# A transformer layer on one core: TensorE's work is ordered so that a change of matmul kind is held back further

## The diff under test

The mark by which the planner chooses gets another 0.4 us (`STAY`) for a TensorE piece that changes the kind of matmul; the modelled start stays as it was. The offsets `START`, `WANTED` and `SOONER` are replaced by another set, with `SOONER` naming more pieces. Pieces, their instructions, and the banks and slots that there are do not change; order and placement do.

```diff
@@ -97,15 +97,15 @@
 LAG = {PE: 0.2, ACTE: 0.1, DVE: 0.1, POOL: 0.15, SP: 2.0}
 LANDS = {"gather": 2.8, "ids": 8.0, "rows": 4.0, "store.norm": 3.1}
 
-START = {"first": (-35.8, 12.7, 0.4, -48.6), "qkv": (-24.0, -40.8, 90.2, 271.0), "self": (-90.2, -6.3, 28.9, 12.5), "cross": (-22.6, -33.7, 16.5, 28.1), "mlp": (51.5, 70.9, 23.1, -65.9)}
-WANTED = {"product": 144.2, "bias": 63.1, "ones": 84.7, "masks": 212.9, "positions": 99.0, "trig": 165.1, "parts": 308.2, "experts": 0, "rank": 153.2, "turns": 72.2, "ids": 33.2, "rows": 161.1}
-
-SOONER = {"p2s": 6.0, "p1c": 6.0, "hT.out0": 9.0, "unheadc": -13.0, "cctxT.out": -15.0, "nmc": 16.0, "k.out": -17.0, "p1s": -22.0, "cctxT": 24.0, "hT": 25.0, "qk": -35.0, "v.out": -35.0, "nT.out": -38.0, "silu": 39.0, "nT": -44.0, "gate.add": 45.0, "pvs": 46.0, "am": -47.0, "cdense": 49.0, "tanh": -65.0, "sels": 67.0, "pT": 69.0, "ckv": 70.0, "splitc": 74.0, "miT": 75.0, "cdense.out": 76.0, "nms.out": 80.0, "qT": -82.0, "up": 89.0, "unheads": 92.0, "down": 95.0, "norm1": 110.0, "dense": -121.0, "cv.out": -155.0, "turn": 292.0}
+START = {"first": (-74.2, -8.4, -3.0, -188.6), "qkv": (11.6, 63.3, 155.1, 213.7), "self": (-53.9, -3.3, 22.1, 23.5), "cross": (-29.1, -43.2, 10.0, 30.2), "mlp": (40.0, 103.3, 60.2, 55.5)}
+WANTED = {"product": 141.8, "bias": 6.9, "ones": 87.1, "masks": 254.7, "positions": 131.6, "trig": 147.5, "parts": 437.0, "experts": 22.4, "rank": 148.6, "turns": 42.3, "ids": 55.5, "rows": 200.0}
+
+SOONER = {"unheadc": 68.0, "p1s": -32.0, "nT": -169.0, "ckv": 91.0, "splitc": 100.0, "miT": 76.0, "qT": -115.0, "up": 90.0, "down": 184.0, "norm1": 82.0, "rotate": 58.0, "gather": -115.0, "v": -10.0, "norm2": 88.0, "cdense": 47.0, "square3": -26.0, "ciT.out": -78.0, "cctxT.out": 12.0, "pT.out": 39.0, "am": 43.0, "miT.out": 50.0, "tanh": -60.0, "ciT": -92.0, "dense": 18.0, "hT.out0": 3.0, "cq.out": 107.0, "pT": 129.0, "am.out": 25.0, "kT": -69.0, "maxc": 32.0, "cv.out": 76.0, "down.out": -81.0, "k.out": 25.0, "square2": -41.0, "store.norm": -32.0, "pvs": 22.0, "scatter": 27.0, "cctxT": 24.0, "y.out": 10.0, "hc.out": -49.0, "p2c": 7.0, "nT.out": 5.0, "nms": -36.0, "exps": -26.0, "hs.out": 44.0, "rstd1": -18.0, "rstd3": -149.0, "turn": 35.0, "square0": 51.0, "expc": 32.0, "nmc": 15.0, "s0.max": 5.0, "splits": 31.0, "pvc": 21.0, "hT.out1": -27.0, "ck.out": -34.0, "square1": -78.0, "scale0": -4.0, "gate.tanh": 9.0, "rstd0": 18.0, "cctx.out": 2.0, "sels": -70.0, "y": -21.0, "dense.out": -29.0, "norm3": 12.0, "qk": -2.0, "q.out": -24.0, "gate.add": 50.0, "cq": -6.0, "maxs": -62.0, "s0.norm": -19.0, "ctx.out": 25.0}
 PULL = 0.005
 EXPS = ("p2s", "p2c")
 
 KINDS = {**dict.fromkeys(("p1s", "p2s", "p1c", "p2c"), 32), **dict.fromkeys(("pvs", "pvc"), 1)}
-CHANGE = 0.2
+CHANGE, STAY = 0.2, 0.4
 LOADED = {"in": (5.0, 8.0, 11.0, 15.0), "x": (10.0, 17.0, 21.0, 22.0), "bias": 8.5, "sorting": 8.5, "mask": 14.0, "gate": 9.0, "qkv": 20.0, "late": 25.0, "mlp": 36.0}
 
 
@@ -314,7 +314,7 @@
                 continue
             change = CHANGE if w["engine"] == PE and KINDS.get(key[0]) != kind else 0.0
             start = max(at, clock[w["engine"]] + change, got[1], min(slot_free.values()) if w["slot"] else 0.0)
-            mark = (start + PULL * rank[key], rank[key], key)
+            mark = (start + PULL * rank[key] + (STAY if change else 0.0), rank[key], key)
             if best is None or mark < best[0]:
                 best = (mark, key, start, got[0])
         assert best, "no piece of work can begin"
```

## The computation

```python
x = _L0_xattn_ref(x, ctx_1024, W_mem, W_gate, b_gate, norm_w)   # y, scores, softmax, gate, rmsnorm
...
x = rms_norm(hidden_states, ln_in_w)
mixed = jnp.where(vm, x @ v_qkv, x @ l_qkv)          # vm picks an expert for each token
q, k = apply_rotary(q, k, position_ids, l)
ctx = sdpa(q, k, v, causal=True)                      # 16 heads of 16
attn_out = jnp.where(vm, ctx @ v_dense, ctx @ l_dense)
hidden_states = residual + attn_out
cq = heads(ci @ cq_w, NH, CHD)                        # 16 heads of 8
ckv = encoder_outputs @ ckv_w
cctx = sdpa(cq, ck, cv, causal=False)
hidden_states = hidden_states + cctx @ cdense_w
v_out = jax.nn.silu(mi @ v_gate) * (mi @ v_up) @ v_down
l_out = jax.nn.silu(mi @ l_gate) * (mi @ l_up) @ l_down
hidden_states = hidden_states + jnp.where(vm, v_out, l_out)
```

## Where the time went without the edit

| | |
|---|---|
| time, median of 3 runs | 316.2 us (315.53 to 316.65) |
| profiled execution: time, span | 315.53 us, 313.8 us |
| mean granted TensorE clock | 0.994 |
| TensorE busy | 294.8 us, 94% of the span, 2628 matmuls |
| TensorE weight loads busy | 200.5 us |
| VectorE busy | 178.3 us, 57% |
| ScalarE busy | 122.7 us, 39% |
| GpSimd busy | 76.0 us, 24% |
| TensorE's share of the chain that ended last | 76% |

### One profiled run, no edit

The page is one execution under the profiler, slowest core; times in us unless marked ns, Lnnn a source line. Parts: engine busy times, 40 slices in busy tenths (PEclk is TensorE's granted clock), DMA queues, the critical chain, the costliest instruction groups (busy, mean ns, idle before and its releaser), DMA issues.

```text
span 313.8 us, 6434 instructions
## 1 busy us (share of the span) xinstructions
PE 294.8 (94%) x2628; PEld 200.5 (64%) x2628; DVE 178.3 (57%) x328; ACT 122.7 (39%) x249; POOL 76.0 (24%) x104
## 2 busy tenths in 40 slices
PE   7799999999998999999999898999999999999993
PEld 3588844864776556565675464776566667876682
DVE  0569979779146777545857618843872136324431
ACT  2245251320553465175354574368127613122110
POOL 5002488301520533040010034040012111530013
PEclk9899999999999999999999999999999999999999
DMA  7999500100000000000000011012002201220001
GB/s 266 343 398 428 222 1 0 3 2 1 2 2 2 0 3 2 0 2 2 2 0 2 2 37 65 16 57 69 0 17 70 69 17 67 69 83 2 0 3 48
DMA packets 9707, 18.61 MB, mean 59 GB/s; under 512 B 2766, under 2 KB 6351, under 8 KB 9296
## 3 DMA queue, kind: packets, MB, share of 16 engines
q1 hardware_dynamic: 7088, 13.84, 11.6%
q0 software_dynamic: 1408, 3.15, 3.3%
q10 hardware_dynamic: 1184, 1.23, 1.3%
HBM read 15.33 MB, written 3.29 MB: 59 GB/s over the span
## 4 chain that ended last, share of the span: by engine, by line
PE 76%; DVE 8%; ACT 4%; issue 3%; DMA 3%; POOL 3%; SPq 1%; POOLq 0%; DVEq 0%
PE wide L1064 68%; PE wide L1100 3%; ACT probs L733 3%; DMA near<-in_near 3%; DVE mx L924 2%; PE wide L1268 2%; POOL token_at L603 2%; DVE mx L919 2%; PE wide L1395 2%; SPq L529 1%; DVE home L888 1%; PE wide L1219 1%; POOL rstd L595 1%; PE wide L1374 1%; ACT near L748 0%
## 5 line engine op out<-in xcount | busy, mean ns | idle before, releaser
L733 ACT ACTIVATE probs<-wide 128x1024 f32<-128x1024 f32 x56 | 54.6, 1024 | 26.6 <-PE wide L1064 26.6
L924 DVE TENSOR_REDUCE mx<-wide 128x4 f32<-128x1024 f32 x32 | 37.7, 1218 | 12.3 <-PE wide L1064 12.1
L1064 PE MATMUL wide<-qkv,TVL 128*128 128x512 f32 (+1 forms) x128 | 43.4, 488 | 0.4 <-DVE mx L919 0.3
L1064 PE MATMUL wide<-w_up,home 128*128 x128 | 40.2, 456 | 0.9 <-issue 0.7
L1064 PE MATMUL wide<-home,near 32*128 32x256 f32 (+2 forms) x528 | 39.6, 372 | 1.5 <-ACT home L767 0.8
L919 DVE TENSOR_REDUCE mx<-wide 128x4 f32<-128x1024 f32 (+1 forms) x24 | 28.2, 1218 | 18.2 <-PE wide L1064 18.2
L1064 PEld LDWEIGHTS wide<-qkv,TVL 128*128 128x128 f32 x128 | 23.5, 190 | 14.6 <-issue 13.0
L1064 PE MATMUL wide<-near,home 32*128 32x512 f32 (+1 forms) x256 | 31.0, 569 | 0.5 <-ACT near L710 0.4
L1064 PEld LDWEIGHTS wide<-home,near 32*128 32x128 f32 (+1 forms) x528 | 23.4, 185 | 12.6 <-issue 4.5
L1064 PEld LDWEIGHTS wide<-w_up,home 128*128 128x128 f32 x128 | 23.1, 190 | 11.8 <-issue 2.1
L629 POOL TENSOR_SCALAR_AFFINE_SELECT probs<-probs 128x512 f32<-128x512 f32 (+1 forms) x24 | 19.3, 814 | 46.5 <-ACT probs L733 46.5
(11 more groups left out here) (154 smaller groups left out, 417.6 us busy)
## 6 DMA issues: line engine op xcount, KB each, us to landing
w_up<-in_up SPq DMA_DIRECT2D x2, 1380.0 KB, 16.9
near<-in_near SPq DMA_DIRECT2D x4, 384.0 KB, 7.1
qkv<-in_qkv SPq DMA_DIRECT2D x2, 768.0 KB, 13.2
w_down<-in_down SPq DMA_DIRECT2D x1, 1536.0 KB, 22.2
X<-in_x SPq DMA_DIRECT2D x4, 256.0 KB, 11.8
x_rows<-X SPq DMA_DIRECT2D x4, 256.0 KB, 2.4
x_rows<-home SPq DMA_DIRECT2D x4, 256.0 KB, 2.1
norm_w<-in_norm_w SPq DMA_DIRECT2D x1, 512.0 KB, 9.5
```

What stands on the lines that cost most here:

```text
L733: act.activation(probs[slot][:], wide[place[scores, b, u // 2][u % 2 * 2] // 2][:], ACT.Exp).then_inc(done[name].sem, 1)
L924: dve.tensor_reduce(mx[:, b, n, 2 * hf:2 * hf + 2, 2 * ip:2 * ip + 2], wide[place["p1c", b, u // 2][u % 2 * 2] // 2][:].rearrange("p (j h ...
L1064: return nc.tensor.matmul(out, lhsT, rhs, start=start, stop=stop, skip_group_check=True, **kw)
```

## Forecast, written ahead of the run

TensorE was taken to bound the kernel, busy 294.83 of 314 us, with about 10.3 us of gaps to win. The sum was 316.2 - 3.5 + 1.2, about 313.9; it predicted 314.0 us, range 309.5 to 319.5.

## On the chip

Slower: a run takes 0.51% more time than it did.

The changed kernel took 317.87 us (median of 8 runs, 317.19 to 318.85) and the kernel before 316.23 us (8 runs, 315.53 to 317.06): 1.0051 times as long, with a 95% interval of 1.0038 to 1.0064. It is slower by 1.6 us. The two profiled executions took 318.04 and 315.53 us, with spans of 315.7 and 313.8 us.

The account below looks back on a forecast made before the run.

Parts of the forecast that it names:

- the price of a change: TensorE gaps where the matmul kind changes around scores, 0.16 to 0.35 us each, read as the change's cost.
- 15 gaps of 0.2 to 0.3 us: In the attention, perhaps a third of the kind changes go as scores pair up, taking 3 to 4 us off.
- The count: On TensorE, perhaps a third of the changes of matmul kind go, about 15 gaps.
- the first 20 us: Inputs still landing; 3.7 us of TensorE's 19.2 us not busy lie here, which the change can hardly touch.
- a risk to the scores: New offsets and longer score runs: TensorE waits for VectorE's maxima some twelve times by 0.4 us, about 320 us; slower 0.32.
- waits of longer runs of scores: Two score pieces in a row fill all eight banks; TensorE may stand up to 0.4 us, 1 to 1.5 us in all.
- 3.5 and 1.2: In the attention, 3.5 us gained from fewer kind changes and 1.2 us lost to TensorE standing in longer score runs.

## Looking back

### Why the prediction was wrong

**The outcome and its cause.** A gain of 2 us was forecast and the kernel became 1.6 us slower. From the piece that waits for the last input to TensorE's end it took 292.22 us in place of 290.78. With the old order ahead of the first scores and the new one behind, this stretch took 291.50 us; with the new order up to the first projection and the old one behind, 291.53 us. So about half of the loss, 0.7 us, is the new order ahead of the scores, where no kind of matmul changes, and half is the new order of the attention and the MLP. There longer waits took more than fewer changes gave: from the first scores to its end TensorE is busy 1.6 us less, about what 16 changes fewer (69 for 85) are worth at the 0.11 us each measured below, and idle 2.5 us more. (That is 0.9 us net and not 0.7; one piece of transposes, about 0.5 us, has moved behind the first scores in the new order.)

**The step that failed: the price of a change.** The prediction read the idle time in front of pieces that follow scores, 0.16 to 0.35 us, as the cost of changing the kind of matmul, and took 15 gaps of 0.2 to 0.3 us off. The count was right and the price was not. With a small whole-array matmul put between each of 21 pairs of score pieces, which adds 42 changes, the kernel before took 317.52 us; with a small matmul of 32 rows at the same places it took 316.33 us. That is 1.2 us for 42 changes, 0.03 us each. In TensorE's own time it is more, 4.5 us or 0.11 us each, but 3.3 us of this fell into waits that were there anyway. So 16 changes are worth between 0.5 us, by the first figure, and 1.8 us, by the second, and not 3.5; this is an estimate, since the 16 lie at other places than the 42.

The gaps themselves are waits: two score pieces fill all eight banks, and what follows has to wait until the first bank's reader is done. At the first of the 21 places it came 2.69 us behind the pair's first piece with two changes more and 2.70 us without, and at 17 of them within 0.03 us at the same distance. The timeline of the kernel before had said so: it named VectorE's maxima as what ended the gaps at 110.81, 118.91 and 122.92 us, and ScalarE's exponentials at 114.52.

The Trainium skill's page "TensorEngine Tiling (Array Packing)", section "Key Properties", says that changing the tiling mode drains TensorE. The trace agrees that a change costs something: 0.22 us there and back, with the small matmul in it. The same page of the Trainium skill, section "PSUM Bottleneck", says that tiling speeds up TensorE but not the reading of its results, so that the latter may bind. The trace agrees, with the unmoved 2.7 us.

**The step that was left out: the new offsets at the start.** The prediction held that the change could hardly touch the first 20 us, and named the new offsets only as a risk to the scores. The wait for inputs was indeed the same, but the pieces behind it are reordered: ahead of the first scores all pieces are of one kind, so the rule does nothing there, and the replaced offsets do it all. TensorE then waits 0.85 us for the fourth batch's softmax, with ScalarE's copy for its next piece moved from 24.11 to 27.05 us, and 0.64 us for the first batch's norm: 24.19 us to the first projection in place of 22.71. With the old order behind it, half of this is given back by the first scores.

**The other side that was named: waits of longer runs of scores.** The prediction expected pairs of score pieces, and allowed 1 to 1.5 us for waits of up to 0.4 us each. The kernel before had 21 pairs already; the new order has 17 and, new to it, three runs of four. As two pieces fill all the banks, the third or fourth has to wait: 0.78, 0.47, 1.21 and 1.21 us for ScalarE's exponentials, 3.7 us in all, where the kernel before has no such place. That these waits are the half of the loss behind the first scores is the likely reading. It is not shown, since no run broke up the runs of four. Cutting the exponentials to half their columns after a slot's first use does not show it either: from the first scores to the end it took 3.3 us off the changed kernel and 2.9 us off the kernel before, but it left 2.8 of the 3.7 us standing.

**The range** of 309.5 to 319.5 us held the time, since it allowed for a loss of 3 us as well; the forecast side was the wrong one. By TensorE's measured figures the sum behind the first scores is 1.6 us gained and 2.5 us lost, where the prediction had 3.5 and 1.2, and the loss at the start stood in no term.

**The rule and the offsets.** With the 0.4 us added and the old offsets kept, the kernel took 343.17 us at 70 changes, 26 us more than the kernel before; fewer changes are no measure of a better order. The new offsets without the 0.4 us were not run, so how the loss behind the first scores divides between the two stays open. The planner itself had the direction: in its own model, which charges 0.2 us for each change, the order before ends at 307.0 us, the changed one at 311.3 and the rule with the old offsets at 331.4.

### What to carry to other kernels

Idle time at a change of state is not yet the price of that change: read what released it, and if the row names a reader of a bank, add the change alone, beside a control, and see how much of it reaches the next piece and how much goes into a wait. A named wait is not a gain either; shorten its releaser in both kernels before taking the difference, and look whether the shortening reached the wait in question. When an order is replaced as a whole, cross the halves of old and new at a place where both have done the same work, and compare stretches between fixed marks, which here agreed within 0.1 us where the order was the same and the granted clock did not fall, while the medians scattered by half a microsecond and more.

### What was not expected of the hardware

A change from rows of 32 to the whole array and back, with a 128 by 32 matmul in it, cost 0.22 us on TensorE (1.42 for 1.20 us from one score piece to the next); a matmul of 32 rows at the same place cost 0.01 us (1.20 for the 1.19 of the kernel before).

In the profiled execution of the kernel before the granted clock was 0.91 in the first 20 us, for 1.00 in the changed one: behind an idle 1.33 us TensorE fell to the lower of its two levels (1.2 of 2.4 GHz), and the product at 13.24 took 2.05 us in place of 1.10. In the changed kernel an idle time of 1.34 us at the same place brought no fall, so the length of the idle time alone does not decide. It cost nothing there, because the next input landed only at 17.90 us. In the kernel before with short exponentials the fall came one input later, behind an idle 2.00 us, and the first projection was 1.7 us later from the mark (24.42 for 22.71).
